# Where ScalarE copies the attention output out of PSUM: in the middle of a group of four exponentials, or ahead of the next group

**Trace summary.** The page is one execution under the profiler, slowest core; times in us unless marked ns, Lnnn a source line. Parts: engine busy times, 40 slices in busy tenths (PEclk is TensorE's granted clock), DMA queues, the critical chain, the costliest instruction groups (busy, mean ns, idle before and its releaser), DMA issues. The chain is left out here.

```text
span 1631.9 us, 25131 instructions
## 1 busy us (share of the span) xinstructions
PE 1556.7 (95%) x8340; PEld 938.6 (58%) x8340; DVE 1013.4 (62%) x1887; ACT 961.1 (59%) x1816; POOL 413.3 (25%) x753
## 2 busy tenths in 40 slices
PE   5999999999999999999959999999999999999997
PEld 2433333333343333433327877888888888888885
DVE  7999999999999999999523233233333323333322
ACT  2788888888888898898833323333333333333332
POOL 4254454454444444444320000010100001010100
PEclk9999999999999999999979999999999999999999
DMA  4455545546656656655246657666666766666640
GB/s 150 146 162 179 185 158 183 185 156 212 206 171 214 205 168 217 198 172 188 86 154 248 265 209 257 210 214 207 209 215 183 228 192 211 209 214 183 209 141 26
DMA packets 156942, 306.92 MB, mean 188 GB/s; under 512 B 12240, under 2 KB 49104, under 8 KB 156048
## 3 DMA queue, kind: packets, MB, share of 16 engines
q1 hardware_dynamic: 151536, 288.21, 54.8%
q0 software_dynamic: 5280, 17.11, 2.6%
HBM read 202.18 MB, written 50.92 MB: 155 GB/s over the span
## 5 line engine op out<-in xcount | busy, mean ns | idle before, releaser
L1143 DVE TENSOR_REDUCE maxes<-v_bank 128x1 f32<-128x512 f32 x1024 | 643.0, 677 | 27.5 <-PE v_bank L879 27.4
L702 ACT ACTIVATE probs<-a_bank 128x512 f32<-128x512 f32 x1024 | 552.8, 615 | 87.0 <-PE a_bank L892 85.1
L879 PE MATMUL v_bank<-kst,qst 64*128 64x512 f32 x1024 | 413.2, 480 | 13.4 <-DMA qst<-pad_row 8.6
L892 PE MATMUL a_bank<-qst,kst 64*128 64x512 f32 x1024 | 401.9, 464 | 20.2 <-ACT probs L702 19.9
L892 PEld LDWEIGHTS a_bank<-qst,kst 64*128 64x128 f32 x1024 | 169.2, 184 | 326.7 <-ACT probs L702 209.7
L813 ACT ACTIVATE half_h<-v_bank 128x512 f32<-128x512 f32 x132 | 79.2, 600 | 380.0 <-PE v_bank L1034 333.9
L1293 DVE TENSOR_TENSOR leaky<-v_bank,half_h 128x512 f32<-128x512 f32 x132 | 91.3, 691 | 335.5 <-ACT half_h L813 335.4
L906 PE MATMUL o_bank<-probs,vt 128*32 128x512 f32 x2048 | 273.4, 606 | 0.5 <-ACT probs L702 0.5
L679 POOL DMA_INDIRECT out<-rows_in x33 | 34.7, 1051 | 748.1 <-DVE rows_in L1317 742.6
L1055 PE MATMUL a_bank<-w_buf,act_t 128*128 128x512 f32 x864 | 223.4, 397 | 0.0
L879 PEld LDWEIGHTS v_bank<-kst,qst 64*128 64x128 f32 x1024 | 173.4, 189 | 30.4 <-DVE maxes L1143 16.0
(11 more groups left out here) (122 smaller groups left out, 1485.7 us busy)
## 6 DMA issues: line engine op xcount, KB each, us to landing
w_buf<-up_t SPq DMA_DIRECT2D x120, 512.0 KB, 4.2
w_buf<-down_t SPq DMA_DIRECT2D x120, 512.0 KB, 4.2
kst<-kparts SPq DMA_DIRECT2D x96, 256.0 KB, 5.2
qst<-qparts SPq DMA_DIRECT2D x96, 256.0 KB
up_t<-w_parts SPq DMA_DIRECT2D x32, 512.0 KB, 2.9
down_t<-w_parts SPq DMA_DIRECT2D x32, 512.0 KB, 4.4
w_buf<-up_t SPq DMA_DIRECT2D x6, 2048.0 KB, 11.4
w_buf<-down_t SPq DMA_DIRECT2D x6, 2048.0 KB, 10.2
```

The lines of the kernel that those rows point to most:

```text
L702: nc.scalar.activation(probs[:, q % 4, j, :], a_slot(it, s, j)[0][:, :], ACT.Exp, scale=SCALE).then_inc(a_read, 1)
L879: nc.tensor.matmul(bank[:, :], qst[top:top + HALF, slot, hp, c * P:(c + 1) * P], kst[top:top + HALF, slot, hp, :], start=True, stop=True). ...
L892: nc.tensor.matmul(bank[:, :], kst[top:top + HALF, slot, hp, c * P:(c + 1) * P], qst[top:top + HALF, slot, hp, :], start=True, stop=True). ...
L1143: nc.vector.reduce_max(maxes[:, score_slot(r, s), n:n + 1], v_slot(it, s, j)[0][:, :], AX.X).then_inc(v_read, 1)
```

**Old kernel.**

| what | before |
|---|---|
| median of 3 runs | 1633.66 us (1632.48 to 1638.82) |
| profiled execution, its own time | 1633.66 us |
| span of the profiled execution | 1631.9 us |
| TensorE busy | 1556.7 us, 95% |
| VectorE busy | 1013.4 us, 62% |
| ScalarE busy | 961.1 us, 59% |
| granted TensorE clock, mean | 0.992 of full speed |
| copies of `o_bank`, ScalarE | 64, 602 ns median, from 59.4 to 830.8 us of the span |
| attention stage, 200 to 700 us | VectorE 481.9, ScalarE 443.5, GpSimd 235.2 us busy |

**Reference program.**

```python
# x, ctx: (32, 128, 512) f32; 8 heads of 16 rows each; 2 experts
def xattn(q, k, v):
    qh = q.reshape(b * h, d // h, m)          # 16 x 512 for each of 256 heads
    kh = k.reshape(b * h, d // h, -1)
    vh = v.reshape(b * h, c // h, -1)
    qk = jnp.einsum('bdm,bdn->bmn', qh, kh) * scale      # 512 x 512
    sm = jax.nn.softmax(qk, axis=-1)
    ret = jnp.einsum('bmn,bcn->bcm', sm, vh)
...
x = x + xattn(layernorm(x), ctx, ctx)
x = x + ffn(layernorm(x))     # top-1 of 2 experts, 512 -> 2048 -> 512, a = leaky(h)**2
```

**Modification.** Before, ScalarE copied the finished half of `o_bank` in slots 3 and 7, between the second and the third exponential of the four. After, the four exponentials of every slot stand together; the copy of the first half stands at the beginning of slot 4, and that of the second half at the beginning of slot 0 of the next step. The rest of ScalarE's program, in its order, and those of all other engines stay.

```diff
-            def exps(it, s, heads):
+            def exps(it, s):
 
                 b, q = quad(it, s)
                 if not has(b):
                     return
-                for j in heads:
+                for j in range(GH):
                     sc.wait_ge(a_filled, a_through(it, s, j))
                     if j == 0:
 
...
                 for s in range(NQ):
-                    exps(it, s, range(GH // 2))
-                    if s % NCH == NCH - 1 and has(it):
-                        o_evac(it, s // NCH)
-                    exps(it, s, range(GH // 2, GH))
+                    if s == 0 and has(it - 1):
+                        o_evac(it - 1, 1)
+                    if s == 4 and has(it):
+                        o_evac(it, 0)
+                    exps(it, s)
                     if (s == 1 or s == 3) and has(it):
                         take_weights(it, s)
```

**Predicted.** The prediction took a ScalarE-TensorE loop as the bound: 0.7 and 0.5 us lost at two boundaries, 1.2 us times 32 batches, 39 us, less a little for overlap with idle time, gave 1669 us, between 1645 and 1684.

**After the run.** Slower: a run takes 1.7% more time than it did.

| | before | after |
|---|---|---|
| median | 1634.49 us (1632.11 to 1638.82, 6 runs) | 1662.89 us (1661.28 to 1663.40, 6 runs) |
| ratio | | 1.0171, 95% interval 1.0156 to 1.0186 |
| span of the profiled execution | 1631.9 us | 1659.0 us |
| granted TensorE clock, mean | 0.992 | 0.992 |
| copies of `o_bank`, first to last start | 59.4 to 830.8 us | 60.6 to 857.9 us |

The kernel became 28.4 us slower, inside the attention stage: the part of the span behind the last copy is 801.1 us in both (1631.9 - 830.8 and 1659.0 - 857.9). Per batch the loss is 0.87 us, and 32 of those are 28 us.

The account below looks back on a forecast made before the run.

Parts of the forecast that it names:

- Who paces the stage: Attention stage: a loop of ScalarE and TensorE sets the pace, not VectorE, though VectorE is 96% busy.
- The boundary of the two halves, slot 4: Product starts at 405.9 instead of 405.28, third exponential comes at 407.4 instead of 406.7: loss 0.7 us per batch.
- The boundary of two batches, slot 0: Copy adds 0.60 us before the product, 417.6 instead of 417.13; loss 0.5 us, seen again at the third exponential.
- No slack that would take it back: Loop of ScalarE and TensorE: nothing in it recovers the 1.2 us lost per batch.
- The way to the other side: Earlier third and fourth exponentials end VectorE's two starvations, 0.8 us per batch: 1610 us; faster had chance 0.08.

**Why the prediction was right, and where its sum was too large.**

**The main cause.** ScalarE's two copies of the finished halves of `o_bank` were moved onto the path from the last exponential of one quad to the product of the next, which must wait for the copy. TensorE starts the product of quad 4 later by 0.66 us and that of quad 0 by 0.49 us, and of that 0.28 us come back: 0.87 us lost in each of the 32 batches, 28.4 us in all (1634.49 to 1662.89 us). Each copy was moved alone. The first one at the beginning of slot 4, behind the copies of weights and queries, made 1651.08 us out of 1634.33. With the same four exponentials together, but the copy directly behind them and ahead of those two, it was 1634.07 us: nothing lost, so it is not the grouping that costs there. The second copy directly behind the fourth exponential of slot 7 made 1647.30 us, and the trace shows TensorE idle for 0.57 us before the product of quad 0 until that copy has ended.

**What decides whether such a copy costs.** It is when the copy ends against when the product started until then. In the kernel before, the product of quad 4 started 0.48 us after the fourth exponential (404.80 to 405.28), as TensorE had one more pair of score matmuls to start, and the product of quad 0 only 0.06 us after it (417.07 to 417.13). So the same place, directly behind the fourth exponential, is free for the first copy and not for the second. No run grouped the exponentials of slot 7 with its copy elsewhere; that the grouping costs nothing there is read from the trace alone, where they run up to 0.1 us earlier than before.

**Who paces the stage: right as far as it was tested.** The prediction took a loop of ScalarE and TensorE for the limit and not VectorE, though VectorE was 96% busy between 200 and 700 us: the last exponential frees the product, the matmul behind it feeds the third exponential of the next quad, and so on. With the row maxima cut to half the columns VectorE's busy time in those 500 us fell from 481.9 to 351.7 us, and a batch shrank only from 24.58 to 24.23 us. No run shortened the work of ScalarE or TensorE itself, so that only these two set the rest of the period is argued. The Trainium skill, "Perfetto Trace Analysis", section "Identifying the Most-Contended Engine", names the engine with the highest occupancy as the one to optimise first, and judges TensorE by other measures. VectorE has the highest share of the others, but 27% of VectorE's work taken away bought 1.4% of a batch here, so in this stage the loop between two engines tells more than the shares do.

**The boundary of the two halves, slot 4: right in mechanism and close in size.** The prediction had the product start 0.6 us later and the third exponential 0.7 us later. In the kernel before, the product of quad 4 followed that of quad 3 after 3.69 us (401.59 to 405.28), in the changed one after 4.35 us (413.51 to 417.86), +0.66. The third exponential of slot 4 followed the same product after 5.22 us (401.59 to 406.81) and 5.88 us (413.51 to 419.39), +0.66 as well. The "before" figure is finer than the rows that the prediction had, where six exponentials were one line: cut at that place, the timeline shows the third at 406.81.

```profile
401.59 1.06 PE L906 MATMUL o_bank<-probs,vt 128*32 128x512 f32 x8
...
406.81 2.06 ACT L702 ACTIVATE probs<-a_bank 128x512 f32<-128x512 f32 x4
409.71 1.09 ACT L702 ACTIVATE probs<-a_bank 128x512 f32<-128x512 f32 x2 [0.83 <-PE a_bank L892]
```

**The boundary of two batches, slot 0: right.** Predicted 0.5 us. From the product of quad 7 to the third exponential of slot 0 it took 4.28 us before (414.37 to 418.65) and 4.78 us after (401.33 to 406.11), +0.50.

**"No slack that would take it back": wrong, and this is the step that made the sum too large.** The prediction reckoned 1.2 us per batch and called 32 of them 39 us (they are 38.4), then took off some 3 us that it did not work out, to 1669 us; measured are 0.87 us and 28.4 us. The two losses were there, 0.66 + 0.50 = 1.16 us. But 0.17 us come back between the third exponentials of slots 4 and 5 (2.90 us before, 2.73 after), and 0.11 us between the third exponential of slot 0 and the product of quad 3 (7.51 us before, 7.40 after): 1.16 - 0.28 = 0.88. The second of these lies between the products of quads 0 and 1 (3.02 us before, 2.91 after). The prediction said that no row shows TensorE held back by VectorE. The list of waits indeed has no such entry in that window, but the starts of the matmuls show it. The kernel before, slot 5:

```profile
407.02 1.27 DVE L1143 TENSOR_REDUCE maxes<-v_bank 128x1 f32<-128x512 f32 x2
```

```profile
407.50 0.46 PE L892 MATMUL a_bank<-qst,kst 64*128 64x512 f32 x1
407.75 0.50 PE L879 MATMUL v_bank<-kst,qst 64*128 64x512 f32 x1
408.18 1.06 PE L906 MATMUL o_bank<-probs,vt 128*32 128x512 f32 x8
```

The two score matmuls use different halves of TensorE's rows, and mostly start within 0.1 us of each other; here the second starts 0.25 us after the first, when the first of the two row maxima begun at 407.02 has ended (about 407.7) and freed its bank. The product follows 0.43 us behind it, and is late by about as much. TensorE's records touch one another, so that the gap is booked as busy. Where the changed kernel is late anyway, VectorE has caught up and this delay shrinks or is gone. Two kernels with row maxima over half the columns confirm it. There a batch takes 24.23 us without the change and 25.38 us with it, a difference of 1.15 us, which is the full loss with nothing given back. In the kernel without the change the halving takes 0.11 us from between the products of quads 0 and 1 and 0.24 us from between those of quads 4 and 5, the two places where the change got something back.

**The chances.** The prediction put 0.85 on slower and 0.07 on the same. The change is slower clear of the noise (ratio 1.0156 to 1.0186), but if the same means within 2%, its 1.7% falls there; the 1669 us forecast would have been 2.1%. Without the 0.28 us that come back in each batch the loss would have been some 37 us, 2.3% (an estimate: 32 times 1.15 us).

**The way to the other side did not come about.** The prediction's strongest case for faster was that VectorE's two starvations per batch would vanish. They grew from 16.0 to 27.0 us in 500 us: the delayed product also delays the score matmuls that TensorE has behind it in its program.

**What to carry to other kernels.**

When one engine empties an accumulator that another must refill, compare two times: when the emptying ends in its new place, and when the refill has started until now. As long as the emptying, and the release behind it, is done before that, it is free; later, it costs the difference. Look at each place by itself. Here a copy directly behind the fourth exponential cost nothing at the boundary where the refill came 0.48 us after that exponential, and 13.0 us in 32 batches at the boundary where it came 0.06 us after it; at the first boundary, two other copies ahead of it made it cost 16.8 us. And before adding up losses on a loop, look at the starts of the matmuls, not only at the booked waits, for a second engine that already holds the loop a little: part of the loss comes back there.

**What the runs showed of the hardware that I had not expected.**

- TensorE can be held back with no wait in the list and a busy share of 97% (486.8 of 500 us): in the kernel before, a bank freed late showed only as a start 0.25 us behind that of its partner. The Trainium skill, "Perfetto Trace Analysis", section "Identifying the Most-Contended Engine", calls the busy share of matmuls no good measure of how close a kernel is to roofline, as pipelined ones look smaller in the trace. This trace agrees that the share tells little: the kernel before with halved row maxima needed 24.23 instead of 24.58 us per batch at the same 486.8 us busy.
- An engine's next instruction starts sooner than another engine is released. In the changed kernel the copy that began at 417.07 was followed on ScalarE by an exponential at 417.55, 0.48 us later, but the product that waited for it began at 417.86, 0.79 us later. The other copy of the batch shows the same: 0.48 us to the next exponential (403.83 to 404.31), 0.75 us to the product (404.58). For a copy that TensorE waits for, the whole length of the instruction is therefore to be reckoned (0.64 and 0.60 us) and 0.15 us more, not with the 0.48 us that it costs its own engine.
